# A mixture-of-experts stage in 66 slots of 128 rows in place of 68: quarter pieces for the experts' remainders

**Trace summary.** How to read it: one execution, slowest core, us unless ns; L and a number is a source line. 1 busy time by engine, 2 the same in 40 slices (tenths; PEclk the granted TensorE clock), 3 DMA queues, 4 the chain that set the end, 5 groups by cost and what they waited for, 6 DMA issues and landing times.

```text
span 466.9 us, 10218 instructions
## 1 busy us (share of the span) xinstructions
PE 455.2 (97%) x3048; PEld 377.1 (81%) x3048; DVE 354.9 (76%) x1152; ACT 322.8 (69%) x576; POOL 360.6 (77%) x346
## 2 busy tenths in 40 slices
PE   8999999999999999999999999999999999999993
PEld 4778888888888888888888776777768889989993
DVE  4889778799887898887987889879778656556642
ACT  3776887768877779877888798888762553454340
POOL 4379997599979999889967757777777777277576
PEclk9999999999999999999999999999999999999998
DMA  8611454411134332111121111111442335443110
GB/s 211 200 37 56 142 147 142 137 45 51 53 96 112 122 98 85 46 45 47 51 61 48 57 42 40 65 49 61 131 140 85 111 119 158 130 152 118 38 52 28
DMA packets 69525, 42.10 MB, mean 90 GB/s; under 512 B 9548, under 2 KB 66128, under 8 KB 69472
## 3 DMA queue, kind: packets, MB, share of 16 engines
q1 hardware_dynamic: 63648, 32.13, 24.1%
q0 software_dynamic: 4224, 8.92, 5.5%
q10 hardware_dynamic: 1600, 0.40, 0.4%
HBM read 16.90 MB, written 9.84 MB: 57 GB/s over the span
## 4 chain that ended last, share of the span: by engine, by line
PE 91%; ACT 3%; DVE 3%; DMA 1%; issue 1%; POOL 1%; POOLq 0%; ACTq 0%; DVEq 0%
PE bank L613 20%; PE bank L615 19%; PE bank L614 19%; PE bank L856 12%; PE bank L644 9%; PE bank L779 3%; ACT adj_i L1067 2%; PE bank L832 2%; PE bank L631 2%; PE bank L735 1%; DMA wraw<-in_L_gnn_weight_dram 1%; PE bank L849 1%; POOL out_dram L590 1%; PE bank L678 1%; PE bank L683 0%
## 5 line engine op out<-in xcount | busy, mean ns | idle before, releaser
L1067 ACT ACTIVATE adj_i<-bank,b1c 128x512 f32<-128x512 f32 x132 | 88.7, 687 | 68.1 <-PE bank L615 63.9
L579 POOL DMA_INDIRECT sorted_rows<-xrow,pos x64 | 63.9, 998 | 24.3 <-issue 23.1
L476 POOL TENSOR_TENSOR diff<-hT,n_sb 128x512 f32<-128x512 f32 x48 | 68.2, 1422 | 16.5 <-ACT n_sb L953 16.4
L478 POOL TENSOR_TENSOR diff<-z_sb,diff 128x512 f32<-128x512 f32 x48 | 62.7, 1306 | 3.8
L856 PE MATMUL bank<-wd_sb,adj_i 128*128 x512 | 60.3, 275 | 0.0
L856 PEld LDWEIGHTS bank<-wd_sb,adj_i 128*128 128x128 f32 x512 | 59.0, 192 | 0.3
L613 PE MATMUL bank<-ag_hi,wf_hi 128*128 128x512 f32 x144 | 58.9, 409 | 0.1
L613 PE MATMUL bank<-hT_hi,w_hi 128*128 128x512 f32 x132 | 57.0, 432 | 1.0 <-ACT adj_i L1067 0.7
L614 PE MATMUL bank<-ag_lo,wf_hi 128*128 128x512 f32 x144 | 57.0, 396 | 0.0
L615 PE MATMUL bank<-ag_hi,wf_lo 128*128 128x512 f32 x144 | 56.8, 395 | 0.0
L613 PE MATMUL bank<-hT_hi,whh_hi 128*128 128x512 f32 x132 | 55.9, 424 | 0.0
(11 more groups left out here) (199 smaller groups left out, 1051.7 us busy)
## 6 DMA issues: line engine op xcount, KB each, us to landing
bands<-hT SPq DMA_DIRECT2D x192, 64.0 KB, 2.2
adj_i<-sorted_rows SPq DMA_DIRECT2D x64, 72.0 KB
xrow<-in_x_dram SPq DMA_DIRECT2D x16, 256.0 KB, 3.1
adj_i<-in_adj_dram SPq DMA_DIRECT2D x16, 256.0 KB, 3.4
wd_sb<-in_L_ffn_Wd_dram SPq DMA_DIRECT2D x8, 256.0 KB, 2.8
sorted_rows<-xrow,pos POOLq DMA_INDIRECT x64, 2.3
A<-wd_sb SPq DMA_DIRECT2D x4, 256.0 KB
hT<-wd_sb SPq DMA_DIRECT2D x4, 256.0 KB
```

What stands on the lines that cost most here:

```text
L476: nc.gpsimd.tensor_tensor(diff[:, b, :], hT[:, g, :], n_sb[:, b, :], ALU.subtract).then_inc(diff_ok, 1)
L478: nc.gpsimd.tensor_tensor(diff[:, b, :], z_sb[:, g, :], diff[:, b, :], ALU.mult).then_inc(zd_ok, 1)
L579: nc.gpsimd.indirect_dma_start(out=sorted_rows, out_offset=bass.IndirectOffsetOnAxis(ap=pos[:, g, j:j + 1], axis=0), in_=xrow[:, g * GR + ...
L1067: nc.scalar.activation(HT[:, hb, k, 0:n], HB[k][:, 0:n], ACT.Gelu, bias=b1c[:, k:k + 1]).then_inc(done, 1)
```

**Starting point.**

| | before |
|---|---|
| time, median of 3 | 468.91 us |
| the profiled execution, its own time | 468.69 us |
| span of its trace | 466.9 us |
| PE busy | 455.2 us (97%) |
| PEld (weight loads) busy | 377.1 us (81%) |
| DVE busy | 354.9 us (76%) |
| ACT busy | 322.8 us (69%) |
| POOL busy | 360.6 us (77%) |
| DMA in the trace | 42.10 MB, mean 90 GB/s |
| share of PE in the chain that ended last | 91% |

**Task.**

```python
    def _L0_ffn_ref(x, W1, b1, Wg, bg, Wd, bd):
        C = 128
        HID = 512
        E = 8
        TEMP = 1.0
        orig_shape = x.shape
        xf = x.reshape(-1, orig_shape[-1])
        H = jax.nn.gelu(xf @ W1 + b1, approximate=False)
        probs = jax.nn.softmax((H @ Wg + bg) / TEMP, axis=-1)
        assign = jnp.argmax(probs, axis=-1)
        out = jnp.zeros_like(xf)
        for e in range(Wd.shape[0]):
            y = H @ Wd[e] + bd[e]
            sel = (assign == e)[:, None]
            out = out + jnp.where(sel, probs[:, e:e + 1] * y, 0.0)
        return out.reshape(orig_shape)
    x = x + _L0_gnn_ref(_layernorm(x, axis=-1), adj, ...)
    x = x + _L0_ffn_ref(_layernorm(x, axis=-1), ...)
```

**Patch.** A remainder is cut into pieces of 32 rows (`PIECE = P // 4`), four to a slot, which bounds the number of slots by 66 instead of 68. There are still 17 groups; the last has two slots, and its hidden layer takes 256 columns. The last six slots (the four of the 16th group and the two of the 17th) consist of 24 pieces. Each piece has its own 256 KB copy of weights (24 copies in place of 8, in `A`, `hT` and the front of `xrow`) and its own bias copy of 32 rows; three of each are issued after the row loads of each of the groups 9 to 16. The rows of these slots are loaded in 24 transfers of 32 rows. In `last_rows` the last group's hidden layer is computed in one go between the second and the third slot of the group before. The tables that say which rows and weights a slot takes are worked out for quarters, with one more small VectorE operation. Below, lines that only renumber waits are left out.

```diff
@@ -48,7 +48,7 @@
     REGION = TOK + P
     ROW = P + 16
     MEAN, RSTD, PROB, TOKEN = P, P + 1, P + 2, P + 3
-    PIECE = P // 2
+    PIECE = P // 4
     PIECES = P // PIECE
     SLOTS = -(-((TOK + E * (PIECE - 1)) // PIECE) // PIECES)
     SGROUPS = -(-SLOTS // GR)
@@ -60,10 +60,12 @@
     ACT_ROWS = 3
     EARLY_SG = (EARLY * GR - E + 1) // GR
     EARLY_SLOTS = EARLY_SG * GR
-    WHOLE = (SGROUPS - 1) * GR
+    WHOLE = SLOTS - E * (PIECES - 1) // PIECES
     LATE_WHOLE = WHOLE - EARLY_SLOTS
-    LATE_ENTRIES = LATE_WHOLE + (SLOTS - WHOLE) * PIECES
+    COPIES = (SLOTS - WHOLE) * PIECES
+    LATE_ENTRIES = LATE_WHOLE + COPIES
     LISTS = 2 * E + 1
+    AT_ONCE = 3
 
     h_out = out.rearrange("a n c -> (a n) c")
     sorted_rows = nc.dram_tensor("sorted_rows", ((E + 1) * REGION, ROW), fp32).ap()
...
@@ -157,9 +159,10 @@
         rows = adj_f[:, 2 * KC * NT:2 * KC * NT + RING * GR * ROW].rearrange(
             "p (b s r) -> p b s r", b=RING, s=GR)
         home = sb("home", [P, SGROUPS, GR], u32)
-        wd_last = [t[:, 2 * j:2 * j + 2, :].rearrange("p a n -> p (a n)")[:, h * KC * P:(h + 1) * KC * P]
-                   for t in (A, hT) for j in range(2) for h in range(2)]
-        bd_last = diff[:, 0, :].rearrange("p (s c) -> p s c", s=GR)
+        spare = [t[:, q, :] for t in (A, hT) for q in range(QUAD)]
+        scattered = xrow[:, :, :].rearrange("p g r -> p (g r)")
+        wd_last = spare + [scattered[:, k * KC * P:(k + 1) * KC * P] for k in range(COPIES - len(spare))]
+        bd_last = diff[:, :, :].rearrange("p b (s c) -> p (b s) c", s=GR)
         yb = r_sb[:, :, :].rearrange("p b (s c) -> p b s c", s=GR)
         yo = [half_of[:, b, :].rearrange("p (s c) -> p s c", s=GR) for half_of in (cand, n_sb) for b in range(2)]
 
...
@@ -221,8 +224,11 @@
 
         def places(engine, row, sg, top):
 
-            _, found = nc.values_load_multi_w_load_instructions(row[0:1, sg * GR:sg * GR + slots(sg) * pieces(sg)], engines=(engine,),
-                                                                min_val=0, max_val=top)
+            return entries(engine, row, sg * GR, slots(sg), top)
+
+        def entries(engine, row, at, count, top):
+
+            _, found = nc.values_load_multi_w_load_instructions(row[0:1, at:at + count], engines=(engine,), min_val=0, max_val=top)
             return found
 
...
@@ -327,7 +333,7 @@
 
         def pieces(sg):
 
-            return PIECES if sg == SGROUPS - 1 else 1
+            return PIECES if sg * GR >= WHOLE else 1
 
...
@@ -403,21 +409,29 @@
             sp.dma_start(sorted_rows[E * REGION:E * REGION + P, :], padrow[:]).then_inc(pad_ok, 16)
 
             def load_rows(sg):
-                start = places(mybir.EngineType.SP, row_tab, sg, E * REGION)
+                if pieces(sg) == 1:
+                    start = places(mybir.EngineType.SP, row_tab, sg, E * REGION)
                 if sg >= RING:
                     sp.wait_ge(e_yo, (sg - RING + 1) * GR)
-                n = P // pieces(sg)
-                for k in range(slots(sg) * pieces(sg)):
-                    j, h = divmod(k, pieces(sg))
-                    sp.dma_start(rows[h * n:(h + 1) * n, sg % RING, j, :],
-                                 sorted_rows[bass.ds(start[k], n), :]).then_inc(e_in[sg % RING], 16)
-
-            def load_last(k, wd_at, bd_at):
-
-                j, h = divmod(k, PIECES)
-                of = slice(h * PIECE, (h + 1) * PIECE)
-                sp.dma_start(wd_last[k][:], wd_sb[:, bass.ds(wd_at[k], KC * P)]).then_inc(e_wd, 16)
-                sp.dma_start(bd_last[of, j, :], bd_bc[of, bass.ds(bd_at[k], P)]).then_inc(e_wd, 16)
+                for j in range(slots(sg)):
+                    if pieces(sg) == 1:
+                        sp.dma_start(rows[:, sg % RING, j, :],
+                                     sorted_rows[bass.ds(start[j], P), :]).then_inc(e_in[sg % RING], 16)
+                    else:
+                        part = entries(mybir.EngineType.SP, row_tab, WHOLE + (sg * GR + j - WHOLE) * PIECES, PIECES, E * REGION)
+                        for h in range(PIECES):
+                            sp.dma_start(rows[h * PIECE:(h + 1) * PIECE, sg % RING, j, :],
+                                         sorted_rows[bass.ds(part[h], PIECE), :]).then_inc(e_in[sg % RING], 16)
+
+            def load_last(first):
+
+                wd_at = entries(mybir.EngineType.SP, wd_tab, WHOLE + first, AT_ONCE, (E - 1) * KC * P)
+                bd_at = entries(mybir.EngineType.SP, bd_tab, WHOLE + first, AT_ONCE, (E - 1) * P)
+                for n in range(AT_ONCE):
+                    j, h = divmod(first + n, PIECES)
+                    of = slice(h * PIECE, (h + 1) * PIECE)
+                    sp.dma_start(wd_last[first + n], wd_sb[:, bass.ds(wd_at[n], KC * P)]).then_inc(e_wd, 16)
+                    sp.dma_start(bd_last[of, j, :], bd_bc[of, bass.ds(bd_at[n], P)]).then_inc(e_wd, 16)
 
             sp.wait_ge(tab_ok, 1)
             sp.wait_ge(g_early, EARLY * GR * 16)
@@ -437,11 +451,8 @@
             sp.wait_ge(pad_ok, (E + 1) * 16)
             for sg in range(EARLY_SG, SGROUPS):
                 load_rows(sg)
-                if sg == EARLY_SG + 2:
-                    last_at = (places(mybir.EngineType.SP, wd_tab, SGROUPS - 1, (E - 1) * KC * P),
-                               places(mybir.EngineType.SP, bd_tab, SGROUPS - 1, (E - 1) * P))
-                if inside(sg - EARLY_SG - 2, GR * PIECES):
-                    load_last(sg - EARLY_SG - 2, *last_at)
+                if inside((sg - EARLY_SG - 2) * AT_ONCE, COPIES):
+                    load_last((sg - EARLY_SG - 2) * AT_ONCE)
             for n in range(SETS):
                 sp.wait_ge(e_out[n], sent(n) * 16)
 
...
 
-            held = []
-
...
@@ -847,7 +856,7 @@
                     for h in range(PIECES):
                         c = j * P + h * PIECE
                         last = nc.tensor.matmul(o[h * PIECE:(h + 1) * PIECE, :], HT[:, sg % 2, k, c:c + PIECE],
-                                                wd_last[j * PIECES + h][:, k * P:(k + 1) * P],
+                                                wd_last[(sg * GR + j - WHOLE) * PIECES + h][:, k * P:(k + 1) * P],
                                                 start=(k == 0), stop=(k == KC - 1), tile_position=(0, h * PIECE))
                 return last
 
...
@@ -873,8 +882,6 @@
                     hidden(s % 2, (0, 1), e_w1)
                     at = weights_at(s - 1)
                     hidden(s % 2, (2, 3), e_w1)
-                    if s == SGROUPS - 2:
-                        held.append(weights_at(s))
                 if inside(s + 1, SGROUPS):
                     turned_rows(s + 1)
                 if inside(s - 1, SGROUPS):
...
@@ -895,15 +902,16 @@
             def last_rows():
 
                 one, two = SGROUPS - 2, SGROUPS - 1
-                at_one = held[0]
+                pe.wait_ge(e_h, two * KC)
+                pe.wait_ge(e_wd, 2 * COPIES * 16)
+                slot_alone(one, 0, None)
+                slot_alone(one, 1, None)
                 pe.wait_ge(e_xhi, two + 1)
                 pe.wait_ge(e_xlo, two + 1)
-                for j in range(GR):
-                    pe.wait_ge(e_h, one * KC + j + 1)
-                    hidden(two % 2, (j,), e_w1, cols(two))
-                    slot_alone(one, j, at_one)
+                hidden(two % 2, range(KC), e_w1, cols(two))
+                slot_alone(one, 2, None)
+                slot_alone(one, 3, None)
                 pe.wait_ge(e_h, SGROUPS * KC)
-                pe.wait_ge(e_wd, 2 * GR * PIECES * 16)
                 for j in range(slots(two)):
                     slot_alone(two, j, None)
 
...
@@ -1343,11 +1351,11 @@
                     dve.wait_ge(t_ch, 2)
                     dve.wait_ge(tb, 3)
                     ts(over[:], slot[:], float(-LATE_WHOLE), 0.0, ALU.add, ALU.max).then_inc(t_set, 1)
-                    ts(upward[:, 0, :], ecap[:], -1.0, float(P - PIECE - 1), ALU.mult, ALU.add).then_inc(t_set, 1)
-                    ts(upward[:, 1, :], ecap[:], -1.0, float(P - 1), ALU.mult, ALU.add).then_inc(t_set, 1)
+                    ts(upward[:, 0, :], ecap[:], -1.0, float(PIECE - 1), ALU.mult, ALU.add).then_inc(t_set, 1)
+                    ts(upward[:, 1, :], ecap[:], -1.0, float(PIECE - 1), ALU.mult, ALU.add).then_inc(t_set, 1)
                 if w == 4:
                     dve.wait_ge(t_set, 4)
-                    stt(place[:], over[:], -1.0 / PIECES, slot[:], ALU.mult, ALU.add).then_inc(t_set, 1)
+                    stt(place[:], over[:], 1.0 / PIECES - 1.0, slot[:], ALU.mult, ALU.add).then_inc(t_set, 1)
                 if w == 5:
...
@@ -1526,43 +1534,44 @@
...
-                ts(ends_i[:], ends_i[:], 7, None, ALU.arith_shift_right).then_inc(t_late, 1)
+                ts(ends_i[:, 0, :], ends_i[:, 0, :], 7, None, ALU.arith_shift_right).then_inc(t_late, 1)
+                ts(ends_i[:, 1, :], ends_i[:, 1, :], 5, None, ALU.arith_shift_right).then_inc(t_late, 1)
```

(37 more changed lines are left out.)

**Forecast.** The prediction took GpSimd's queue of output scatters, not TensorE, to bound the kernel's end: 468.91 - 2.59 (two scatters fewer) + 0.4 (longer drain from added DMA traffic) = 466.7 us, range 465.6 to 470.0 us.

**Effect.** Slower: a run takes 8.5% more time than it did.

The changed kernel takes 507.87 us (median of 8 runs, 507.33 to 510.2), the kernel before 468.76 us beside it (468.29 to 470.02): ratio 1.0847, 95% interval 1.0824 to 1.0869, which is 39.1 us slower. The traced execution of the changed kernel took 509.69 us itself, so its times run up to 1.8 us longer than those of the median.

The account below looks back on a forecast made before the run.

Parts of the forecast that it names:

- the side that was given a chance of 0.21: Whole kernel: the changed kernel would be slower than the one before by over 0.2%; chance 0.21.
- A slot costs the end one of GpSimd's output scatters: End of the kernel, GpSimd's gapless scatters: two slots fewer remove two scatters of 1.295 us, saving 2.59 us.
- TensorE takes as long for a slot of four 32-row pieces as for one of two 64-row pieces: TensorE's last matmuls: quarter pieces run as fast as halves, 1.92 us for two slots of halves; relief hidden behind GpSimd.
- The 16 added weight copies (4.2 MB) and the smaller row loads: Mostly 385 to 430 us: added DMA traffic lengthens GpSimd's drain after group 6 and moves the end, counted at 0.4 us.
- The strongest way to the other side: Around 390 to 405 us: copies fill the DMA rings, lengthening GpSimd's drain or delaying rows; 471.3 us; slower side's chance 0.21.
- Its first half: GpSimd's drain after group 6: the tripled copies' traffic makes it 8.18 - 3.21 = 5.0 us longer, giving 471.3 us.
- Its second half: Row loads of groups 9 to 11: the rows come late behind the copies; the alternative stated for the same 471.3 us.

**Why the prediction was wrong.**

The kernel became 39.1 us slower (507.87 against 468.76 us) because the sync engine, which issues the row loads in order with everything else, got more instructions than it can work off in time. A group is four slots of 128 rows. For each of the groups 9 to 15 it had issued four row loads and two copies, 5.0 us in all; the change made that four row loads, six copies and two more table reads, 11.0 us, where TensorE needs 6.8 us for a group. For the groups 16 and 17 come 24 quarter row loads of 32 rows with a table read for every four, 17 us without the copies that stand between them. The last rows were issued 50 us later than before. The proof is the variant that kept every byte of the weight copies and put them into few transfers at fixed addresses: 467.24 us. The DMA engines were not late: rows landed 1.5 to 3.1 us after their issue.

The time lies far outside the range of 465.6 to 470.0 us, and on the side that was given a chance of 0.21. Point by point:

- *A slot costs the end one of GpSimd's output scatters, so two slots fewer save 2 x 1.295 = 2.59 us.* The mechanism held, once rows came on time: with the copies merged, GpSimd issued its last 18 scatters 1.295 us apart, TensorE was done at 458.9 us and the last scatter began at 462.5 us, and the kernel took 467.24 us, 2.1 us less than the kernel before on that chip (ratio 0.9955, 0.9942 to 0.9969). The missing half microsecond stays open. In the trace the chain of scatters started 1.4 us later than in the kernel before; one trace of each does not show that as more than scatter between executions, since GpSimd's last scatter before the first drain began anywhere from 395.6 to 397.1 us in the six traces.
- *TensorE takes as long for a slot of four 32-row pieces as for one of two 64-row pieces.* Right: 3.70 us for four slots of quarters against 1.92 us for two of halves.
- *The 16 added weight copies (4.2 MB) and the smaller row loads were priced at 0.4 us, as DMA traffic that lengthens a drain.* This is the step that failed. The copies were counted in bytes; their price was in instructions, and the table reads and the added bias copies were not counted at all. In place of 0.4 us the added instructions cost about 40 us: 40.6 us went when they were merged. The prediction never asked who issues them and how long each takes there. The figures were to be had in the trace before: in it a weight copy and its bias copy took 0.50 and 0.52 us of the sync engine, four row loads 1.89 us, and a group 5.0 us against TensorE's 6.8. Three pairs in place of one already add 2.7 us (two more at 1.35 us, the distance from 404.34 to 405.69 us in the changed kernel), which is over the slack of 1.8 us before any table read is counted; the two table reads per group bring 3.0 us more. No run shows the 0.4 us: the drain stayed as long as it was.
- *Shares of the parts.* With the addresses of the copies read once and all transfers kept, the kernel took 489.09 us: 18.8 us of the loss go with the table reads. Another 21.9 us lie between that and the variant with merged copies: the issuing of 48 transfers in place of 11, and the last two table reads. With whole row loads in the last six slots alone it took 494.3 us: 13.6 us go with the quarter row loads. These two need not add up with the rest, since each part costs only what is left over TensorE's 6.8 us.
- *The strongest way to the other side: the copies' traffic makes GpSimd's `drain()` after group 6 longer, or the rows of groups 9 to 11 come late behind the copies; 471.3 us.* Its first half was wrong. With copies of 8 KB in place of 256 KB the time stayed at 507.8 us. GpSimd's idle time at that drain was 8.18 or 8.19 us in the kernel before, the changed one and all four variants, while the traffic between 397 and 405 us ranged from 49 to 221 GB/s. Reading 8.18 - 3.21 us as the work of traffic was a guess from two events. Its second half named what came to pass, rows late behind the copies, but without a mechanism and without a price of its own: the 5.0 us were the drain's. VectorE waited for late rows for 57.7 us in all.
- *A part not foreseen: the clock.* With TensorE idle in stretches of up to 12.1 us, the mean granted clock between 410 and 500 us was 0.81 in place of 1.00, and matmuls of 512 columns followed each other every 0.43 us after a wait, at a granted clock of 0.50 (1.2 GHz), in place of 0.23 at 1.00 (2.4 GHz). That lengthens what the waits leave, as in 8 matmuls of one slot that took 2.07 us against 1.05 before. It goes with the late rows: the clock's mean over the whole trace was 0.964 in the changed kernel and 0.997 in the variant with merged copies. Its share was not measured apart.

On issue cost the Trainium skill ("DMA: Bandwidth & Descriptors", section "Issuing engines are not separate DMA queues") says that the sequencer's time to initiate a DMA "is usually small relative to the DMA itself". For one transfer the trace agrees: a row load took 0.33 us to issue and landed 2.1 us (median) after it. But four row loads are in flight together, while their issues stand one behind the other in one queue. The sum of the issues and address reads, not the transfers, was what held the kernel up.

**What to carry to other kernels.**

Before adding transfers to a queue, add up its instruction time per stage: here about 0.5 to 0.7 us for a transfer at an address from a register, the register work included, and 1.5 us for a read of three table values. Compare that sum with the time the stage's bottleneck engine takes; the table of busy times does not show it. Loads that the critical engine needs must not stand in one queue behind copies that are needed only later and use up the slack. If many small pieces are wanted, merge their copies or save address reads first, as the bytes of 24 copies cost nothing here when they were issued in 10 transfers.

**What the runs showed of the hardware.**

- A copy of 16 columns took the sync engine as long to issue as one of 512: 0.51 to 0.52 us; issue time did not go with bytes.
- A row load of 32 rows took 0.32 us of the sync engine and one of 128 rows 0.33 us, with about 0.2 us of register work between two.
- The DMA engines carried 298 GB/s over 10 us at a share of 0.86, while TensorE was busy throughout (merged copies, 380 to 390 us).
- GpSimd's first drain left it idle for 8.18 or 8.19 us in six traces, at 49 to 221 GB/s. The second left it idle for 3.21 us in the kernel before and 3.41 us with merged copies. What the first one waits for stays open.
- After a wait of 10.6 us TensorE ran at a granted clock of 0.50 until 488.4 us and at 1.00 from 488.9 us; the same matmul took 0.63 us busy, then 0.39 us.
